# Fetches, fillers and lookup parts rearranged around attention, router, routed FFN and scan

### Which function is being tuned?

```python
h = s4d_kernel(x, log_dt, B_ri, inv_A_real, A_imag, 512)   # 16 x 256 x 512
h = h + linear_attention(layernorm(h), wq, bq, wk, bk, wv, bv, wo, bo)   # 16 heads, elu(.)+1 for Q and K
# routed FFN: the 32 best of 256 tokens
x = layernorm(h)
logits = (x @ Wr + br)[..., 0]
weights, idx = top_k(logits, 32); tokens = sort(idx)
out = gelu(x[tokens] @ W1 + b1) @ W2 + b2                  # 512 -> 2048 -> 512
h = h + x.at[tokens].add(softmax(weights) * out)           # h takes x too
# selective scan, 16 states, with dt of rank 64
z = layernorm(h)
B = z @ W_B.T; C = z @ W_C.T
dt = softplus((z @ W_dt_in.T) @ W_dt_out.T + b_dt_out)
s_t = exp(A * dt_t) * s_{t-1} + dt_t * B_t * z_t;  y_t = C_t . s_t + D * z_t
h = h + y
# gated FFN whose weights are lut[idx], a table of 16 numbers: gate, up and down, 512 x 1376 each
f = layernorm(h)
h = h + down(silu(gate(f)) * up(f))
```

### Which lines change?

Six biases move to tiles that live through S4D, and are fetched there together with the weights of Q and K; to make room, S4D's intermediate tiles lie in the lookup's leaves and its sums in the upper half of a larger tile, whose place half of W2 takes later. The next index words are fetched ahead of W2. GpSimd's add of the router waits for the logits. The ranks and the choice are made ahead of the maximum, and the chosen tokens gathered ahead of the sum of exponentials. The last image's weights and its spreading move into the FFN block, behind its first product. Rank, B and C are one product of 96 columns, where rank had 64 and B and C stood three times in 96 more. Two filler groups of the scan's opening go, one group in the router has two fillers for three. The parts move.

```diff
-FIRST_PARTS = 7
-A_PARTS = ((0, 2, 0, 1, 12), (3, 2, 0, 2, 7))
+FIRST_PARTS = 1
+A_PARTS = ((5, 2, 0, 1, 12), (3, 2, 0, 2, 7))
-SCAN_PARTS = (7, 2, 3, 2)
-N_PARTS = ([0, 0, 0, 0, 0, 0, 0, 0, 0, 0, 0, 1, 0, 0, 0, 0],
+SCAN_PARTS = (5, 1, 4, 0)
+N_PARTS = ([0, 1, 0, 1, 1, 0, 0, 0, 0, 1, 0, 1, 0, 0, 0, 0],
...
-WARM = (3, 10, 3, 0, 6, 2, 3, 10, 6, 0)
+WARM = (3, 10, 2, 0, 6, 10, 6, 0)
@@ S4D
-        mid = sb("mid", [P, 10, P])
+        mid = lu.leaf[:, :, :]...            # its first 10 * P columns
-        sums = wa[0:L0, :, :, :]...
+        sums = C["home"][0:L0, 2 * KB * DM:6 * KB * DM]...
             lu.load(eng, 2)
+            eng.dma_start(C["bq"][:, :], d["bq"]).then_inc(C["bias_in"], 16)
+            for name in ("bk", "bv", "bo", "Wr", "br"):
+                tile = C[name]
+                eng.dma_start(tile[:, :], d[name].unsqueeze(0).broadcast_to([P, tile.shape[1]])).then_inc(C["bias_in"], 16)
+            for j in range(2):
+                eng.dma_start(wa[:, j], d["w_attn"][j]).then_inc(C["wa_in"][j], 16)
...
             eng.wait_ge(by_token, NB)
-            for j in range(4):
+            for j in range(2, 4):
                 eng.dma_start(wa[:, j], d["w_attn"][j]).then_inc(C["wa_in"][j], 16)
@@ attention: SyncE (the six bias loads gone), GpSimd, VectorE, TensorE
+            lu.load(eng, START_LOADS)
             for q in range(4):
-                fs = slice(q * FB // 4, (q + 1) * FB // 4)
-                eng.dma_start(w2[:, fs], d["W2"][:, fs]).then_inc(C["w2_in"][q], 16)
-            for c in range(START_LOADS, ATTN_LOADS):
+                eng.dma_start(w2[q], d["W2"][:, q * FB // 4:(q + 1) * FB // 4]).then_inc(C["w2_in"][q], 16)
+            for c in range(START_LOADS + 1, ATTN_LOADS):
...
                 eng.wait_ge(y_r, i + 1)
+                eng.wait_ge(lg_r, i + 1)
                 eng.tensor_tensor(h[:, i], h[:, i], yn[:, :, :], ALU.add).then_inc(hb_r, 1)
...
-                eng.tensor_reduce(mx[:, :], row, AX.X, ALU.max).then_inc(r_s, 1)
                 eng.tensor_tensor(rank[:, :], cnt[:, 0, :], cnt[:, 1, :], ALU.add).then_inc(r_s, 1)
-                eng.wait_ge(r_s, base + 6)
-                eng.tensor_scalar(nmx[:, :], mx[:, :], -1.0, None, ALU.mult).then_inc(mx_r, 1)
+                eng.wait_ge(r_s, base + 5)
                 if i:
                     eng.wait_ge(p_g, i)
                 for t in range(T):
                     ins = eng.tensor_scalar(oh[:, t, :], slot[:, :], rank[:, t:t + 1], None, ALU.is_equal)
                 ins.then_inc(oh_r, 1)
+                eng.tensor_reduce(mx[:, :], row, AX.X, ALU.max).then_inc(r_s, 1)
+                eng.wait_ge(r_s, base + 6)
+                eng.tensor_scalar(nmx[:, :], mx[:, :], -1.0, None, ALU.mult).then_inc(mx_r, 1)
...
             def gather(i):
                 eng.wait_ge(oh_r, i + 1)
-                eng.wait_ge(es_r, i + 1)
-                for t in range(T):
-                    eng.matmul(PS[:, 2, SEQ:SEQ + 2], es[:, t:t + 1].broadcast_to([P, P]), ones[:, 0:2],
-                               start=(t == 0), stop=(t == T - 1))
                 for k in range(KB):
                     ...                       # the gather's products
+                ins.then_inc(p_x, 1)
+                eng.wait_ge(es_r, i + 1)
+                for t in range(T):
+                    ins = eng.matmul(PS[:, 2, SEQ:SEQ + 2], es[:, t:t + 1].broadcast_to([P, P]), ones[:, 0:2],
+                                     start=(t == 0), stop=(t == T - 1))
                 ins.then_inc(p_g, 1)
...
             gather(NB - 1)
-            keep_warm(eng, PS, 0, ident, WARM[3])
-            spread(NB - 1)
@@ routed FFN: VectorE makes rz, rw, ow before its parts, ScalarE copies pt before the Gelu, TensorE:
             first(0)
+            eng.wait_ge(ow_r, 1)
+            for t in range(T):
+                for half in range(2):
+                    rows = slice((half + 1) * NT - TOPK, (half + 1) * NT)
+                    ins = eng.matmul(PS[rows, 2, t * P:(t + 1) * P], ow[:, t, :], C["ident"][:, :], start=True, stop=True)
+            ins.then_inc(p_t, 1)
             first(1)
@@ scan: B and C split into three bf16 parts by four operations where there were five
-                src = PS[0:3 * BCR, MB + 1, 0:SEQ]
...
+                src = PS[DTR:DTR + BCR, MB, 0:SEQ]
+                high, middle, low = (slice(g * BCR, (g + 1) * BCR) for g in range(3))
+                eng.tensor_copy(bc[high, p, :], src).then_inc(bc_s, 1)
+                eng.tensor_tensor(b1[middle, :], src, bc[high, p, :], ALU.subtract).then_inc(bc_s, 1)
+                eng.tensor_copy(bc[middle, p, :], b1[middle, :]).then_inc(bc_s, 1)
+                eng.tensor_tensor(bc[low, p, :], b1[middle, :], bc[middle, p, :], ALU.subtract).then_inc(bc_r, 1)
...
-                    ins = eng.matmul(PS[0:DTR, MB, 0:SEQ], wp[:, k, 0:DTR], zT[:, k, :], start=(k == 0), stop=(k == KB - 1))
-                ins.then_inc(p_rk, 1)
-                for k in range(KB):
-                    ins = eng.matmul(PS[0:3 * BCR, MB + 1, 0:SEQ], wp[:, k, DTR:DTR + 3 * BCR], zT[:, k, :],
-                                     start=(k == 0), stop=(k == KB - 1))
+                    ins = eng.matmul(PS[0:DTR + BCR, MB, 0:SEQ], wp[:, k, :], zT[:, k, :], start=(k == 0), stop=(k == KB - 1))
                 ins.then_inc(p_pj, 1)
...
-            keep_warm(eng, PS, YB, ident, WARM[5])
             projections(0)
-            keep_warm(eng, PS, YB, ident, WARM[6])
             dt_product(0)
```

More of the change, by code:

```diff
@@ L239, in s4d_phase @@
         Q = lent(2 * 2 * HC * LC).rearrange("p (u r a q) -> p u r a q", u=2, r=2, a=HC)
-        mid = sb("mid", [P, 10, P])
+        mid = lu.leaf[:, :, :].rearrange("p j n -> p (j n)")[:, 0:10 * P].rearrange("p (j n) -> p j n", j=10)
         pool_own = lent(2 * HC * L0)
@@ L255, in s4d_phase @@
         OUT = 4
-        sums = wa[0:L0, :, :, :].rearrange("p j k n -> p (j k n)").rearrange("p (c m a) -> p c m a", c=NB, m=HH * L1)
+        sums = C["home"][0:L0, 2 * KB * DM:6 * KB * DM].rearrange("p (c m a) -> p c m a", c=NB, m=HH * L1)
         loaded, x_in = sem("loaded"), sem("x_in")
@@ L592, in normalised, with attention_phase @@
             ins.then_inc(done, 1)
-def attention_phase(nc, PS, d, C, h, lu, wa, fx, w2, pt):
+def attention_phase(nc, PS, d, C, h, lu, wa, fx, w2, pt, ol):
     ctx = ExitStack()
@@ L607, in lent @@
             return lu.w[:, free[0]:free[0] + n * m].rearrange("p (n m) -> p n m", n=n)
[L608 to L613, removed]
+        bq, bk, bv, bo, wr, br = (C[name] for name in ("bq", "bk", "bv", "bo", "Wr", "br"))
         mask = sb("mask", [P, VA])
@@ L646, in attention_phase @@
         ex = sb("ex", [P, T])
[L647 to L651, removed]
+        es, rz, rw = ol[:, 0:T], ol[:, T:T + 1], ol[:, T + 1:2 * T + 1]
+        oh, ow = (ol[:, (j + 1) * T * TOPK:(j + 2) * T * TOPK].rearrange("p (t k) -> p t k", t=T) for j in range(2))
         assert free[0] >= LW * (PARTS_BY["routed"] // 9 + 1) and PARTS_BY["routed"] % 9 < LEAF_FREE[5]
-        c_in, const_s = sem("c_in"), sem("const_s")
+        bias_in, const_s = C["bias_in"], sem("const_s")
         st1_s, mv1_r, rs1_r = sem("st1_s"), sem("mv1_r"), sem("rs1_r")
@@ L663, in attention_phase @@
         pt_zero = sem("pt_zero")
-        ex_r, es_r, p_g, w_s, ow_r, fx_r, p_t, pt_r = (
-            sem(n) for n in ("ex_r", "es_r", "p_g", "w_s", "ow_r", "fx_r", "p_t", "pt_r"))
+        ex_r, es_r, p_x, p_g, w_s, ow_r, fx_r, p_t, pt_r = (
+            sem(n) for n in ("ex_r", "es_r", "p_x", "p_g", "w_s", "ow_r", "fx_r", "p_t", "pt_r"))
         WQ, WK, WV, WO = range(4)
@@ L683, in _ @@
         def _(eng):
-            eng.dma_start(bq[:, :], d["bq"]).then_inc(c_in, 16)
-            for tile, name in ((bk, "bk"), (bv, "bv"), (bo, "bo"), (wr, "Wr"), (br, "br")):
-                eng.dma_start(tile[:, :], d[name].unsqueeze(0).broadcast_to([P, tile.shape[1]])).then_inc(c_in, 16)
+            lu.load(eng, START_LOADS)
             for q in range(4):
-                fs = slice(q * FB // 4, (q + 1) * FB // 4)
-                eng.dma_start(w2[:, fs], d["W2"][:, fs]).then_inc(C["w2_in"][q], 16)
-            for c in range(START_LOADS, ATTN_LOADS):
+                eng.dma_start(w2[q], d["W2"][:, q * FB // 4:(q + 1) * FB // 4]).then_inc(C["w2_in"][q], 16)
+            for c in range(START_LOADS + 1, ATTN_LOADS):
                 lu.load(eng, c)
@@ L752, in gathered @@
             def gathered(i):
-                eng.wait_ge(p_g, i + 1)
+                eng.wait_ge(p_x, i + 1)
                 eng.activation(fx[:, :, i * TOPK:(i + 1) * TOPK], PS[:, 3, 0:KB * TOPK].rearrange("p (k r) -> p k r", k=KB),
@@ L799, in _ @@
             lu.scalar_leaves(eng, "attention")
-            eng.wait_ge(c_in, 6 * 16)
+            eng.wait_ge(bias_in, 6 * 16)
             run(step)
@@ L805, in _ @@
             lu.scalar_leaves(eng, "routed")
-            spreading(NB - 1)
         @block.vector
@@ L981, in _ @@
```

(66 more changed lines are left out.)

### What does the profiler show before the change?

The page is one execution under the profiler, slowest core; times in us unless marked ns, Lnnn a source line. Parts: engine busy times, 40 slices in busy tenths (PEclk is TensorE's granted clock), DMA queues, the critical chain, the costliest instruction groups (busy, mean ns, idle before and its releaser), DMA issues.

```text
span 543.4 us, 5634 instructions; the slowest of 8 cores (535.0 to 543.4 us)
## 1 busy us (share of the span) xinstructions
PE 400.9 (74%) x1934; PEld 274.5 (51%) x1934; DVE 440.2 (81%) x604; ACT 294.9 (54%) x392; POOL 156.4 (29%) x137
## 2 busy tenths in 40 slices
PE   0045695693699698897995757545696897999997
PEld 0045695351664543432544445334585784788443
DVE  4999995564599898375889896898999998899952
ACT  1159579294097082464777433754455651878720
POOL 5699700301004005001038643364344330000000
PEclk9997796798699896687886556557598898999999
DMA  5000001898010119111110000000010100110002
GB/s 160 1 1 1 1 2 39 269 225 280 0 40 0 39 41 308 49 40 37 29 40 1 0 0 2 0 0 0 2 38 2 39 2 0 40 39 21 1 0 77
DMA packets 9532, 25.31 MB, mean 47 GB/s; under 512 B 3744, under 2 KB 4384, under 8 KB 7968
## 3 DMA queue, kind: packets, MB, share of 16 engines
q1 hardware_dynamic: 9504, 24.96, 15.8%
HBM read 23.90 MB, written 1.05 MB: 46 GB/s over the span
## 4 chain that ended last, share of the span: by engine, by line
PE 28%; DVE 14%; issue 8%; ACT 3%; POOL 0%; DVEq 0%; ACTq 0%; POOLq 0%
PE PS L1724 12%; DVE sc_states L1516 8%; PE PS L1736 7%; PE PS L563 3%; DVE sc_states L1524 2%; PE PS L1704 2%; PE PS L1631 1%; DVE lu_leaf L188 1%; PE PS L1650 1%; PE PS L1653 1%; PE PS L1672 1%; ACT PS L1394 1%; DVE lu_w L188 1%; ACT lu_leaf L175 1%; ACT sc_bs L1382 1%
## 5 line engine op out<-in xcount | busy, mean ns | idle before, releaser
L175 ACT ACTIVATE lu_leaf<-lu_word,lu_lut,lu_step 128x1024 f32<-128x1024 uint8 (+2 forms) x119 | 138.0, 1196 | 44.0 <-DVE lu_w L188 27.3
L1327 POOL TENSOR_TENSOR sc_states<-sc_du,sc_bs 128x1024 f32<-128x1024 f32 x32 | 80.0, 2521 | 103.7 <-ACT sc_bs L1382 69.8
L188 DVE COPY_PREDICATED lu_leaf<-lu_word,lu_leaf 128x1024 f32<-128x1024 uint8 (+2 forms) x68 | 87.7, 1335 | 2.2 <-PEq L598 2.2
L1724 PE MATMUL PS<-sc_xn,lu_w 128*128 128x256 f32 (+1 forms) x352 | 82.7, 395 | 1.1 <-ACT sc_xn L1400 1.1
L188 DVE COPY_PREDICATED lu_w<-lu_word,lu_leaf 128x1024 f32<-128x1024 uint8 (+2 forms) x51 | 66.0, 1297 | 14.0 <-ACT lu_w L175 13.0
L1394 ACT ACTIVATE PS<-sc_dt,sc_A 128x256 f32<-128x256 f32 x128 | 54.9, 466 | 38.7 <-DVE sc_states L1516 38.5
L1516 DVE TENSOR_TENSOR_SCAN sc_states<-PS,sc_states 128x512 f32<-128x512 f32 x64 | 74.5, 1206 | 1.1 <-ACT PS L1394 1.0
L1724 PEld LDWEIGHTS PS<-sc_xn,lu_w 128*128 128x128 f32 (+1 forms) x352 | 68.6, 198 | 12.2 <-ACT sc_xn L1400 1.4
L543 PE MATMUL PS<-s_QB,lu_w 128*32 128x64 f32 x512 | 35.5, 243 | 45.3 <-ACT s_QB L378 34.9
L1704 PE MATMUL PS<-ident,sc_states 128*128 128x128 f32 x256 | 47.2, 346 | 15.3 <-DVE sc_states L1524 15.3
L543 PEld LDWEIGHTS PS<-s_QB,lu_w 128*32 128x32 f32 x512 | 35.1, 127 | 45.6 <-POOL lu_w L279 45.6
(11 more groups left out here) (213 smaller groups left out, 573.6 us busy)
## 6 DMA issues: line engine op xcount, KB each, us to landing
lu_word<-in_idx SPq DMA_DIRECT2D x15, 512.0 KB, 4.4
wa<-in_w_attn SPq DMA_DIRECT2D x4, 1024.0 KB, 12.0
w<-in_W SPq DMA_DIRECT2D x4, 1024.0 KB, 23.6
wa<-in_W SPq DMA_DIRECT2D x4, 1024.0 KB, 13.1
out_h<-h SPq DMA_DIRECT2D x4, 256.0 KB, 2.1
ff_b<-in_b SPq DMA_DIRECT2D x2, 256.0 KB, 3.7
lu_word<-in_idx SPq DMA_DIRECT2D x1, 384.0 KB, 3.2
s_xc<-in_xc SPq DMA_DIRECT2D x1, 256.0 KB, 4.4
```

Of the source, the lines that this page charges most:

```text
L175: eng.activation(out, self.bit(c, 0), ACT.Identity, bias=self.lut[:, 2 * j:2 * j + 1], scale=self.step16[:, j:j + 1]).then_inc(self.leaf_r, 1)
L188: eng.copy_predicated(part(to), self.bit(c, bit + 1), part(src)).then_inc(self.merged, 1)
L1327: eng.tensor_tensor(bu[:, n % RING], du[:, p], bs[:, n % RING, :].unsqueeze(1).broadcast_to([P, KB, SEQ]), ALU.mult).then_inc(bu_s, 1)
L1724: ins = eng.matmul(PS[0:m, gate_bank(b, k), j * SEQ:(j + 1) * SEQ], lu.w[:, at_w:at_w + m], fT[:, kb, :], start=(kb == 0), stop=(kb == KB ...
```

### How fast was the old version?

| what | value |
|---|---|
| median of three runs | 549.06 us |
| profiled execution | 545.15 us; span of its slowest core 543.4 us |
| spans and clock of the cores | 535.0 to 543.4 us; 0.826 to 0.860 |
| VectorE, TensorE, ScalarE, GpSimd busy | 81%, 74%, 54%, 29% |
| chain: TensorE, VectorE, issue, ScalarE | 28%, 14%, 8%, 3% |
| one leaf (ScalarE), one merge (VectorE) | 1.2 us, 1.3 us |
| in the states: a scan, a multiply (VectorE) | 1206 ns, 1221 ns |
| granted clock, 300 to 400 us, 400 to 450, 450 to 543 | 0.62, 0.93, 0.98 |
| TensorE busy in 450 to 543 | 86.1 of 93 us |

### What was expected?

Bound by a chain of short waits, with VectorE (81% busy) and ScalarE carrying the table lookup between them. 6.5 + 4.5 + 4.8 - 5.2 + 1.5 = 12.1 us off 549.06, given as 537.5 us, range 531 to 545.

### Did it help?

New time over old: 1.0114, so slower.

The changed kernel took 554.21 us (median of four runs, 553.79 to 554.46), the kernel before 548.64 (547.75 to 565.96): ratio 1.0114 with a 95% interval of 1.0057 to 1.0171. It is slower by 1.1%, where 537.5 us had been forecast, in a range of 531 to 545. Every ratio in this document compares the executions near the fastest of each kernel, while a median takes all of them. The profiled execution took 553.79 us.

The account below looks back on a forecast made before the run.

Parts of the forecast that it names:

- a clock lower by a tenth in the last stages: Strongest way to no gain: fewer fillers lower TensorE's granted clock, costing over 12 us, 550 us; slower given 0.02.
- The move of the weights of Q and K is worth nothing.: Start of attention: the weights of Q and K are not waited for, so fetching them earlier gains nothing.
- Start of attention: First K-V product starts about 6.5 us earlier, with one lookup part ahead, biases early and index words ahead of W2.
- VectorE's two waits: Start of attention: VectorE waits 4.37 us for ScalarE's Q exponentials and 3.17 us for index words queued behind W2.
- Router and FFN: FFN begins about 4 us earlier; with up to 2 us from holding GpSimd's add back, together 4.5 us.
- Scan's opening: Two filler groups and one product go, 7.5 us, limited to about 4.8 us.
- The rows: Scan's opening: profile rows giving filler groups of 2.10 and 3.15 us and a product of 2.29 us to remove.
- three leaves and the split of B and C: Scan's opening: lookup leaves and B/C parts that limit the 7.5 us gain to about 4.8 us.
- States: First image's states: four merges move in where VectorE's period is its own work, 4 x 1.3 = 5.2 us given back.
- 1.5 regained: Second image's projection is shorter by 2.3 us, partly on the chain, counted as 1.5 us gained.

Follow-up runs that it names:

- the scan part of the change undone: Changed kernel with the scan's fillers, separate products, scan lookup parts and first image's states put back as before; 558.66 us on the second chip.
- The router, FFN and scan parts without the attention part: Changed kernel with moved fetches, index-word order and lookup parts around attention put back as before; 543.71 us, ratio 0.9853.
- The attention part alone: Kernel before plus only the moved fetches, index words ahead of W2, and one lookup part ahead of attention, five behind; 548.08 us, second chip 548.69.

### Why was the prediction wrong?

The forecast was 537.5 us, in a range of 531 to 545; 554.21 were measured, slower than before by 1.1%. The main cause is TensorE's clock in the last FFN. In the profiled execution one pair of cores was granted 0.81 of full speed there, and its products took 91.6 us where they had taken 76.0, so 15.6 us were lost where TensorE alone sets the time. By spans and mean clocks a pair ended as far behind in all five executions of the first timing, and in 7 of 8 later ones on a second chip. The one execution of the same program without it took 540.98 us.

Point by point:

- **The sum assumed the last FFN's products at the speed of before.** This is the step that failed: it had no term for them, and they cost 15.6 us. Of a clock lower by a tenth in the last stages the forecast said that it would follow from fewer fillers, so from too little work, and come to 550 us. That size came near by luck, as its mechanism was wrong. TensorE was at 1.00, busy without a gap from 457.3 to about 463 us, when it fell to 0.81. With the scan part of the change undone, its fillers among it, that level was still there in 4 of 5 executions. In the changed kernel itself it came in 12 of 13.
- **"The move of the weights of Q and K is worth nothing."** TensorE did not wait for them before, and gains nothing from their move; that holds. But the moved fetches (these weights, the biases and the index words together) were not free. With them alone taken out of the changed kernel, it took 546.46 us, a ratio of 0.9905 (0.986 to 0.9949) to the kernel before, and the last FFN's 0.81 came in 3 of 12 executions for 7 of 8. With them alone added to the kernel before, all eight cores of the profile fell to 0.81 at 111 us, and there the 32 products of K and V took 17.0 us for 13.9; the time stayed the same (ratio 0.9989). How they act is open. They let W2 come at 336 to 352 GB/s on the slowest core where 67 to 175 came before (112 to 116 us), but other cores stayed at 1.00 with as much, and some fell with 121 to 181 GB/s.
- **Start of attention, 6.5 us forecast.** The first K-V product began 4.8 us earlier on a core that never left full speed, and 5.5 on the slowest (138.22 to 132.77). VectorE's two waits went as forecast. The sum counted on more than that gave: on the core at full speed TensorE still waits 4.00 us for VectorE (9.03 before), and on the slowest the wait fell by 8.6 us (10.96 to 2.39), of which products at 0.81 took back 3.1.
- **Router and FFN, 4.5 us forecast.** 4.4 us measured: 1.4 up to the logits and 3.0 up to the FFN. The ranks did not suffer from GpSimd's add beside them (0.48 us each, as before, when the add was over).
- **Scan's opening, 4.8 us forecast.** 1.7 us measured (10.5 less 8.8). The rows were read from a core at 0.81, where the fillers ended last. On a core at full speed the product of dt began 0.21 us behind the split of B and C in the kernel before, so the fillers had cost nothing there. The forecast named three leaves and the split of B and C as the limit, but not what stands behind dt: five leaves between dt's exponentials and the first state's, where one stood before. VectorE waits 5.05 us for them.
- **States, 5.2 us given back for four merges and 1.5 regained.** 3.7 forecast, 4.2 measured (10.5 less 6.3).

Without the clock the terms sum to 6.2 us on a core at full speed, half of the 12.1 forecast. The forecast's own subtraction was off too: 549.06 less 12.1 is 537.0, not 537.5. The one execution without the lower level in the last FFN, 540.98 us, lies 3.5 us above the forecast and inside its range. The router, FFN and scan parts without the attention part took 543.71 us, ratio 0.9853 (0.974 to 0.9967), and with them most of the gain is had, on the one chip where that was run. The attention part alone measured 0.9985 and 0.9991 on two chips, no difference.

What stays open is why the last FFN, whose instructions did not change, falls to 0.81 more often. The program from the second image's states on is the same with the attention part alone (4 of 10) and in the changed kernel (7 of 8). If these counts differ by more than chance, the cause lies in what came before or in how the cores stand to each other. One sign of the second: in the profiles where a pair fell only in the last FFN, its two cores had begun it within 0.05, 0.33 and 0.44 us of each other, while most other pairs were 0.5 to 8 us apart. But two pairs that were 0.06 and 0.25 us apart did not fall. No run varied this alone.

TensorE: Matmul & The Clock Gate, of the Trainium skill (Seeing it yourself), tells of a peak-current limiter that takes a whole die to 13/16 of the clock once three of its cores run dense products. The trace agrees on the level, 0.81. It does not agree on the reach: cores 4 and 5 had it while 6 and 7 of their die stood at 1.00 with the same products, and by that rule all eight cores would have had it there. Here the measurement decides: in every profile of these runs both cores of a pair had it or neither. The Trainium skill also says there that the limiter depends on the data; no run here shows that.

### What carries over to other kernels?

Before counting gains in an eight-core kernel whose end is dense float32 products, look at the granted clock of every core. Where some pairs already stand at 0.81 somewhere, a rearrangement that leaves the last stage untouched can make that level frequent there, as this one did, and cost more than it gains. Price such a level from the rows (here 15.6 us on 76.0) and give it a real chance where all cores meet in one long stretch of products. Read waits from a core at full speed too, since the slowest core may show limits that are not there at full speed. Judge by several executions and chips, and count how often the lower level comes, as a median of few executions can hide it.

### What did the runs show of the hardware?

- Three levels of TensorE's granted clock: 1.00, 0.50 and 0.81. A down product of 128x512 took 592 ns at 1.00 and 698 at 0.81. The 0.50 came behind idle time: in the kernel before TensorE stood idle from 127.3 to 138.2 us, and the clock was 0.50 from 131 to 144. The 0.81 came on busy cores and held across the gaps: after a stretch at 0.50 a core of the changed kernel came back to 0.81, until 274 us on four cores and until about 330 on two.
- The 0.81 comes to both cores of a pair within about 1 us (cores 4 and 5 of the changed kernel both between 462.5 and 463 us). Its frequency differed between two chips: the kernel before had it in the last FFN in 1 of 25 executions on one and in 8 of 25 on the other.
- VectorE and GpSimd can hold each other up. Of two equal passes of VectorE over two SBUF tiles, both inside the span of GpSimd's add (205.20 to 212.17 us), the first took 0.69 us and the second 2.71; with the add behind them they took 0.70 and 0.69. The add itself took 6.97 us among lookup merges and those passes, and 2.35 beside reads of PSUM. SBUF — State Buffer, of the Trainium skill (Who interferes with whom), says that a VectorE instruction with two SBUF inputs contends with a GpSimd one that reads SBUF. The second pass and the add agree; the first pass shows that not every overlap costs.
